# Residual and shared-expert adds of the later tiles on VectorE instead of GpSimd, in a fused cross-attention and mixture-of-experts kernel

**Profile.** One profiled execution on the slowest core, in us unless ns is written; L12 is line 12 of the kernel. 1 busy time (PEld: TensorE's weight loads), 2 busy tenths in 40 slices (PEclk: granted clock), 3 DMA queues, 4 the chain that ended last, 5 costly groups with the idle time before them and its releaser, 6 DMA issues.

```text
span 842.5 us, 17143 instructions
## 1 busy us (share of the span) xinstructions
PE 775.2 (92%) x4685; PEld 697.3 (83%) x4694; DVE 437.4 (52%) x931; ACT 304.4 (36%) x592; POOL 520.5 (62%) x377
## 2 busy tenths in 40 slices
PE   4678799989698889999999999999999999999994
PEld 3665687876576789999999999999999999999993
DVE  5989697878777344334333333433343343333434
ACT  1467346477341223322233333223333322323330
POOL 1332677486676888340788554485884387888480
PEclk9897999999899999999999999999999999999998
DMA  8476249992233446252466445256556256999898
GB/s 296 133 275 240 80 144 342 406 358 100 70 128 126 162 139 195 98 182 86 143 192 184 127 157 180 86 179 191 179 179 179 77 188 140 221 220 219 192 211 289
DMA packets 68348, 153.56 MB, mean 182 GB/s; under 512 B 6721, under 2 KB 8769, under 8 KB 68321
## 3 DMA queue, kind: packets, MB, share of 16 engines
q0 software_dynamic: 23888, 70.86, 30.9%
q1 hardware_dynamic: 43280, 80.26, 28.0%
q10 hardware_dynamic: 1152, 2.10, 0.7%
HBM read 85.43 MB, written 67.76 MB: 182 GB/s over the span
## 4 chain that ended last, share of the span: by engine, by line
PE 73%; DVE 14%; POOL 5%; ACT 2%; issue 2%; DMA 2%; SPq 0%; DVEq 0%; ACTq 0%
PE bank L764 38%; PE bank L781 21%; PE bank L1230 4%; POOL dispatched L598 4%; PE bank L772 3%; PE bank L896 2%; DVE onehot L1856 1%; PE bank L789 1%; PE bank L919 1%; PE bank L946 1%; DVE amax L1737 1%; DVE row_max L1784 1%; DVE xa L1781 1%; DMA wa<-in_fside_BxS2xS_dram 1%; POOL wa L581 1%
## 5 line engine op out<-in xcount | busy, mean ns | idle before, releaser
L764 PE MATMUL bank<-ring,xr_hi 128*128 x1264 | 262.5, 330 | 1.6 <-DVE xr_lo L2185 1.6
L764 PEld LDWEIGHTS bank<-ring,xr_hi 128*128 128x128 f32 x1264 | 211.3, 189 | 8.8 <-issue 2.1
L781 PE MATMUL bank<-ring,ht_hi 112*128 (+1 forms) x570 | 181.1, 399 | 4.0 <-ACT spare L1397 2.7
L764 PE MATMUL bank<-ring,xr_lo 128*128 x632 | 153.2, 323 | 0.0
L538 POOL CAST ring<-raw 128x1408 fp32r<-128x1408 f32 x34 | 46.2, 1359 | 138.4 <-PE bank L764 119.4
L1286 ACT ACTIVATE ht_hi<-bank 128x384 fp32r<-128x384 f32 x95 | 46.6, 491 | 227.8 <-PE bank L772 223.8
L781 PEld LDWEIGHTS bank<-ring,ht_hi 112*128 112x128 f32 x570 | 104.4, 189 | 22.8 <-issue 5.2
L2194 DVE TENSOR_TENSOR ht_lo<-bank,ht_hi 128x384 fp32r<-128x384 f32 x79 | 44.1, 558 | 146.6 <-ACT ht_hi L1286 146.6
L781 PE MATMUL bank<-ring,ht_lo 112*128 (+3 forms) x285 | 112.5, 395 | 0.0
L540 POOL TENSOR_TENSOR ring<-raw,ring 128x1408 fp32r<-128x1408 f32 x34 | 110.5, 3249 | 2.8
L2210 DVE TENSOR_SCALAR y_out<-bank,tile_weight 128x512 f32<-128x512 f32 x79 | 59.3, 751 | 100.8 <-PE bank L781 100.8
(11 more groups left out here) (239 smaller groups left out, 1105.2 us busy)
## 6 DMA issues: line engine op xcount, KB each, us to landing
raw<-in_L_ffn_w_routed_dram POOLq DMA_DIRECT2D x32, 704.0 KB, 5.8
x_in<-dispatched SPq DMA_DIRECT2D x79, 264.0 KB, 2.8
expert_out<-zero_rows SPq DMA_DIRECT2D x9, 2304.0 KB, 16.0
expert_out<-y_out SPq DMA_DIRECT2D x79, 256.0 KB, 2.0
raw<-in_L_ffn_w_routed_dram POOLq DMA_DIRECT2D x16, 448.0 KB, 4.2
dispatched<-zero_rows SPq DMA_DIRECT2D x1, 4224.0 KB, 19.6
acc<-in_x_dram SPq DMA_DIRECT2D x4, 1024.0 KB, 11.5
raw<-in_L_ffn_w_routed_dram POOLq DMA_DIRECT2D x16, 256.0 KB, 4.1
```

Of the source, the lines that this page charges most:

```text
L764: last = mm(outs[m], half[:, c * P:(c + 1) * P], ring13(w, slot_at, c, m), start=(c == 0 and half is x_hi and w == HI13), stop=(c == KC - ...
L781: last = mm(into[:, :], half[0:size, c * P:(c + 1) * P], ring2(w, slot_at, c), start=(n == 0), stop=(n == 8))
```

**Starting point.**

| | before |
|---|---|
| time, median of 3 runs | 844.62 us (841.41 to 844.73) |
| profiled execution: time, span | 844.07 us, 842.5 us |
| TensorE busy | 775.2 us (92%) |
| VectorE busy | 437.4 us (52%) |
| ScalarE busy | 304.4 us (36%) |
| GpSimd busy | 520.5 us (62%) |
| granted TensorE clock, mean | 0.975 |

**Task.**

```python
# x: (4, 512, 512) f32; 16 experts, top 4, hidden 352
def reference(...):
    # layer 1: per batch, a quantised gated linear (int8 values, per-row and per-column scales)
    x = x + tanh(g_xattn) * xattn(layernorm(x), w_gate_up, w_down)
    xn = layernorm(x)
    # layer 2: mixture of experts
    scores = sigmoid(xn @ gate_w.T) + gate_b
    weights, indices = top_k(scores, 4);  weights /= weights.sum(-1)
    shared_out = (silu(xn @ w1_shared) * (xn @ w3_shared)) @ w2_shared
    routed_out = sum_k weights[k] * (silu((xn @ w1[e_k]) * (xn @ w3[e_k])) @ w2[e_k])
    return x + tanh(g_ffn) * (shared_out + routed_out)
```

**Change tried.** The residual adds of batches 2 and 3 move from GpSimd to VectorE: the scaled product is written back to its PSUM bank and added to `acc` from there. The gated shared output of tiles 7 to 15 is no longer copied by ScalarE and added by GpSimd: VectorE multiplies by the gate and adds in one instruction, reading PSUM. GpSimd then issues batch 3's 16 scatters without anything between them. Beside this, VectorE writes the choice and the row numbers straight into the arrays that keep them, instead of copying them.

```diff
+        SH_POOL = 7
+        def adds_itself(b):
+            return b >= B - 2
# GpSimd's queue
             scatter(1, 15)
-            for r in range(4):
-                residual(2, r)
             shared_added(1)
...
             fill_first(2)
-            for r in range(4):
-                residual(3, r)
             for j in range(16):
                 scatter(2, j)
-            shared_added(7)
-            shared_added(8)
-            shared_added(9)
-            for j in range(12):
+            for j in range(16):
                 scatter(3, j)
-            shared_added(10)
-            for j in range(12, 14):
-                scatter(3, j)
-            shared_added(11)
-            for j in range(14, 16):
-                scatter(3, j)
-            shared_added(12)
...
-            shared_added(15)
# ScalarE's queue: sh_out_gated(7) to sh_out_gated(15) removed
# VectorE
             def second_out(b, r):
...
+                if adds_itself(b):
+                    step(v.scalar_tensor_tensor(
+                        bank[3 - r % 2][:, :], bank[3 - r % 2][:, :],
+                        small[2]["q_scale"][:, 0, r:r + 1], wscale2[:, :], ALU.mult, ALU.mult))
+                    return
+            def residual(b, r):
+                t = b * ROWS + r
+                settle()
+                v.tensor_tensor(acc_tile(t), bank[3 - r % 2][:, :], acc_tile(t),
+                                ALU.add).then_inc(s["mm_e2"], 1)
+            def shared_added(t):
+                dve.wait_ge(s["sh_y"], t + 1)
+                v.scalar_tensor_tensor(acc_tile(t), bank[7][:, :], gates[:, 1:2], acc_tile(t),
+                                       ALU.mult, ALU.add).then_inc(s["sh_y_e"], 1)
...
-                step(v.tensor_copy(onehot_all[:, bass.ds(b * BE, BE)], onehot[:, :]))
# VectorE's queue
-            for r in range(4):
+            for r in range(0, 4, 2):
                 second_out(2, r)
+                second_out(2, r + 1)
+                residual(2, r)
+                residual(2, r + 1)
             sh_product(6)
...
             second_out(3, 0)
             add_prefix(2)
-            for r in range(1, 4):
+            second_out(3, 1)
+            for r in range(2):
+                residual(3, r)
+            sh_low(8)
+            for r in range(2, 4):
                 second_out(3, r)
-            sh_low(8)
+            for r in range(2, 4):
+                residual(3, r)
             rows(2)
             ln_stats(3, 2)
...
             sh_low(9)
+            shared_added(7)
             sh_product(11)
             sh_low(10)
-            for r in range(4):
+            for r in range(2):
+                normed_low(3, r)
+            shared_added(8)
+            for r in range(2, 4):
                 normed_low(3, r)
             sh_low(11)
+            shared_added(9)
             choose(3)
             weights_and_ranks(3)
             add_prefix(3)
             rows(3)
             sh_product(12)
+            shared_added(10)
             tables()
...
+            shared_added(15)
```

More of the change, by code:

```diff
@@ L134, in flamingo_moe @@
         picked = sb("picked", [P, BE], F32)
-        row_f = sb("row_f", [P, ROWS * TOPK], F32)
         row_u = sb("row_u", [P, ROWS * TOPK], U32)
@@ L669, in _ @@
             fill_first(2)
-            for r in range(4):
-                residual(3, r)
             for j in range(16):
                 scatter(2, j)
-            shared_added(7)
-            shared_added(8)
-            shared_added(9)
-            for j in range(12):
+            for j in range(16):
                 scatter(3, j)
-            shared_added(10)
-            for j in range(12, 14):
-                scatter(3, j)
-            shared_added(11)
-            for j in range(14, 16):
-                scatter(3, j)
-            shared_added(12)
-            shared_added(13)
-            shared_added(14)
-            shared_added(15)
             def first_stage_done():
                 pool.wait_ge(s["sh_h"], TT)
-                pool.wait_ge(s["sh_added"], TT)
+                pool.wait_ge(s["sh_added"], SH_POOL)
                 pool.wait_ge(s["scattered"], 16 * SCATTERS * (B - 1))
@@ L732, in _ @@
             pool.wait_ge(s["out_rows_known"], 1)
-            pool.wait_ge(s["sh_added"], TT)
+            pool.wait_ge(s["sh_added"], SH_POOL)
+            pool.wait_ge(s["sh_y_e"], TT)
             refill(NE, NE % 3, lambda which: None)
@@ L1593, in _ @@
             silu_tables()
-            sh_out_gated(7)
             a2(9)
@@ L1599, in _ @@
                 normed_high(3, r)
-            sh_out_gated(8)
             for r in range(2, 4):
@@ L1605, in _ @@
             scores(3)
-            sh_out_gated(9)
             a1(12)
-            sh_out_gated(10)
             a1(13)
             a2(12)
-            sh_out_gated(11)
             a1(14)
@@ L1614, in _ @@
             a2(14)
-            sh_out_gated(12)
             a1(15)
-            sh_out_gated(13)
             a2(15)
-            sh_out_gated(14)
-            sh_out_gated(15)
             def tile_step(t, k):
@@ L1703, in ln_stats @@
                     dve.wait_ge(x_loaded[b], 16)
+                elif adds_itself(b):
+                    dve.wait_ge(s["mm_e2"], ROWS * b + ROWS)
                 else:
@@ L1809, in gated @@
                 if b and r == 0:
-                    dve.wait_ge(s["x1_done"], ROWS * b)
+                    dve.wait_ge(s["x1_done"], ROWS * min(b, B - 2))
                 v.tensor_tensor(xa2[:, r, :], hid_of(b)[:, r, :], product_bank(b, r)[:, I:2 * I],
@@ L1816, in second_out @@
                     dve.wait_ge(s["wsc_e2"], b + 1)
-                    if b:
+                    if b and not adds_itself(b):
                         dve.wait_ge(s["x1_done"], ROWS * b)
                 dve.wait_ge(s["mm2"], ROWS * b + r + 1)
+                if adds_itself(b):
[3 more added lines that the diff above has]
+                    return
                 v.scalar_tensor_tensor(out2[r], bank[3 - r % 2][:, :],
@@ L1865, in choose, with by_choice @@
                 link(v.tensor_reduce(total4[:, :], top8[:, :, 0:TOPK], AX.X, ALU.add))
+            def by_choice(b):
+                return onehot_all[:, bass.ds(b * BE, BE)]
             def weights_and_ranks(b):
@@ L1885, in weights_and_ranks @@
                 link(v.tensor_tensor(
-                    onehot[:, :].rearrange("p (r k e) -> p r k e", r=ROWS, k=TOPK),
+                    by_choice(b).rearrange("p (r k e) -> p r k e", r=ROWS, k=TOPK),
                     rank[:, :].rearrange("p (r e) -> p r e", r=ROWS).unsqueeze(2).to_broadcast(
@@ L1912, in rows @@
                 settle()
-                link(v.tensor_reduce(row_f[:, :],
+                row_f = row_all[:, bass.ds(b * ROWS * TOPK, ROWS * TOPK)]
+                link(v.tensor_reduce(row_f,
                                      picked[:, :].rearrange("p (j e) -> p j e", e=NE),
@@ L1917, in rows @@
                     dve.wait_ge(s["scattered"], 16 * SCATTERS * b)
-                v.tensor_copy(row_u[:, :], row_f[:, :]).then_inc(s["rows_ready"], 1)
-                link(v.tensor_copy(row_all[:, bass.ds(b * ROWS * TOPK, ROWS * TOPK)],
-                                   row_f[:, :]))
+                v.tensor_copy(row_u[:, :], row_f).then_inc(s["rows_ready"], 1)
             def tables():
@@ L2168, in _ @@
             sh_low(12)
+            shared_added(11)
             more_tables()
@@ L2171, in _ @@
             sh_low(13)
+            shared_added(12)
             sh_low(14)
             sh_product(15)
+            shared_added(13)
             sh_low(15)
+            shared_added(14)
+            shared_added(15)
             def wait_alone():
@@ L2214, in _ @@
             low_rows(0, 0)
-            by_choice = onehot_all[:, :].rearrange("p (j e) -> p j e", e=NE)
+            choices = onehot_all[:, :].rearrange("p (j e) -> p j e", e=NE)
             link(v.tensor_tensor(
-                by_choice, by_choice,
+                choices, choices,
                 row_base[:, :].unsqueeze(1).to_broadcast([P, TT * TOPK, NE]), ALU.mult))
-            link(v.tensor_reduce(out_row_f[:, :], by_choice, AX.X, ALU.add))
+            link(v.tensor_reduce(out_row_f[:, :], choices, AX.X, ALU.add))
             link(v.tensor_tensor(out_row_f[:, :], row_all[:, :], out_row_f[:, :], ALU.subtract))
```

**Estimate beforehand.** VectorE and TensorE were taken to alternate on the critical work until 296 us, then TensorE's tiles. Gains 3.4 + 2.6 + 0.6 + 1.3, losses 1.7, 2.8, 0.3, plus 1 us: about 4.1 us, to 840.5 us (836.0 to 843.5).

**After the run.** New time over old: 1.0068, so slower.

The changed kernel takes 848.91 us (median of 7 runs, 848.08 to 850.16) against 844.62 us: ratio 1.0068, 95% interval 1.0056 to 1.0080. It is slower by 0.7%. Its profiled execution took 849.32 us with a span of 847.7 us, 5.2 us above the span of before.

The account below looks back on a forecast made before the run.

Parts of the forecast that it names:

- A microsecond gained before the first tile load should reach the end: From 296.19 us TensorE runs tile after tile almost without a pause, so time gained or lost earlier should reach the end.
- Batch 3's choice falls from 3.86 to 0.4 us: VectorE's 128x256 comparison in batch 3, beside three GpSimd shared adds: without them about 0.4 us, a gain of 3.4 us.
- Two shared adds out of the scatters, 2.6 us: Batch 3's scatters, 267.3 to 289.5 us, hold two GpSimd adds of 1.3 us; removing them gains 2.6 us.
- Residual adds in batch 2 cost 1.7 us: Batch 2: four VectorE adds at 0.7 us, 2.8 us, partly absorbed by a 1.52 us wait; counted as 1.7 us lost.
- Residual adds in batch 3 cost 2.8 us less 1.3 us for the freed product and conversion: Batch 3: four VectorE adds lose 2.8 us; the row-picking product, 1.30 to 0.43 us, and its conversion gain 1.3 us.
- The nine shared adds cost 0.3 us: Shared adds on VectorE, 6.3 us together, fit mostly into its idle time; 0.3 us counted as lost.
- An even-handed 1.0 us for batch 2's choice: Batch 2's choice, held 7.06 us beside GpSimd's work: freed if moved slightly earlier, less lost if later; 1 us gain counted.
- The steady state of the tiles was taken as unchanged: Second stage, after the first tile load: the forecast has no gain or loss for the time of a tile.
- The strongest way to a slower time: Added VectorE work delays shared products and tables, so TensorE starts tiles late: 11.9 us against 7.9 gained, 848.6 us; slower 0.06.

**Why the prediction was wrong.**

The change was forecast to make the kernel faster, 840.5 us (836.0 to 843.5); it made it slower, 848.91 us. Main cause of the measured outcome: with its shared adds gone, GpSimd starts splitting expert 2's weights 2.1 us earlier, right beside VectorE's instructions that work out the output rows, and these hold up the second tile. The first four tile loads then take 21.9 us instead of 17.6, 4.3 us more. With GpSimd made to wait for the output rows, and nothing else changed, they take 15.6 us and the kernel 843.70 us, against about 848.9 on that chip. Of these 6.2 us, 1.5 are a higher granted clock in the first tile, which is not shown to come from GpSimd.

The forecast put 4.1 us of gain before the first tile load and nothing behind it. In the traces the gain was 1.0 us, 0.7 of it there ahead of every edited instruction; the stall behind it cost 4.3, and a slower steady state 1.9. So even without the stall the kernel is only back at the time of before (843.12 us on that chip): the rest of the forecast gain had gone into residual adds that cost more than was counted, and into the slower steady state.

Point by point:

- **A microsecond gained before the first tile load should reach the end.** This step failed, and it turned the sign. It was read from a TensorE that is almost never idle in the second stage, but a change of who is busy at the handover moved more than the gain: first load 1.0 us earlier, end of the span 5.2 us later. The trace of before held the warning, 40 to 80 us earlier: VectorE's comparisons that make the expert choices of batches 2 and 3 took 7.06 and 3.86 us beside GpSimd's work. The prediction used this for what the change removes, and never asked beside what GpSimd's next work would then fall.
- **Batch 3's choice falls from 3.86 to 0.4 us.** Right: 0.42. With the dropped copy, the way from router result to row numbers took 3.6 us less.
- **Two shared adds out of the scatters, 2.6 us.** Mis-sized: the way from the first scatter's start to the last one's went from 21.99 to 20.58 us, 1.4 us less. The adds are gone, but two scatters take 1.69 and 1.68 us instead of 0.97, where two took 1.35 and 1.07 before. Why was not tried.
- **Residual adds in batch 2 cost 1.7 us.** Mis-sized: to batch 2's normed rows it takes 13.1 us instead of 10.5, 2.7 us more. The eight reads and writes were 0.65 to 0.7 us each, as priced. The prediction named the shared product behind them; what it missed is that the scales of batch 3's weights wait there too, and ScalarE's work on those weights behind that, so that ScalarE makes the standard deviation late and VectorE waits 0.9 us for it before the normed rows.
- **Residual adds in batch 3 cost 2.8 us less 1.3 us for the freed product and conversion.** The freed part came (0.41 us for the product, 0.17 for the conversion instead of 0.70). The cost was larger: from batch 2's products to batch 3's statistics the path grew by 5.6 us in all. In front of batch 3's adds it had grown by 3.2: 2.7 in batch 2, and 0.5 in a stretch where TensorE's granted clock was 0.77 instead of 0.93 (226 to 233 us). So batch 3 adds 2.4 us net instead of 1.5. Its PSUM bank is now free only when the add is done, and TensorE waits 1.9 us for one where it waited 0.2. With the eight adds back on GpSimd and VectorE's queue in its old order, the path took 75.6 us instead of 81.1, and the kernel 843.85 us.
- **The nine shared adds cost 0.3 us.** Near enough: 0.4 us up to batch 3's router result, in the kernel with the residual adds put back, net of two dropped copies.
- **An even-handed 1.0 us for batch 2's choice.** Nothing came: 7.07 us. VectorE's comparison and the GpSimd work beside it both moved by 0.9 us, so they met as before; it took 7.04 to 7.07 us in all five kernels with the change.
- **The steady state of the tiles was taken as unchanged.** Wrong by 1.9 us. The change dropped a 64-byte array, and all arrays behind it moved. Three kernels with the old places (the one before, and two of the changed ones with 64 unused bytes allocated) need 528.7 us from the fourth load to the end, three with the new ones 530.6 to 530.7. The timed runs are too wide to show it; the six traces agree to 0.1 us.
- **The strongest way to a slower time**, all 17 adds on the path and late tables, was not what happened. The tables were ready at 281.0 us, 7.6 us before the last scatter started. That its price of 848.6 us lies next to the measured 848.91 is chance.

The Trainium skill, page "SBUF — State Buffer", section "SBUF: two separate sides", says that VectorE and GpSimd share a pair of ports that one of them holds alone for a whole instruction while the other blocks; on VectorE's side this concerns operations in a two-port mode, and those with two SBUF inputs against a GpSimd operation that reads SBUF. The traces agree for the product: 3.80 us against 1.22 us with GpSimd idle, its end 1.1 us after that of GpSimd's subtraction, about the product's own time; and GpSimd's cast at 2.10 us instead of 1.36. VectorE's reduction of SBUF stayed at 1.22 us beside that cast.

**What to carry to other kernels.**

When work leaves an engine, write down what that engine does next, when, and beside what: a slot freed is a slot for the next job to move into, and adds that look like waste can be what keeps two engines apart. Here one wait of GpSimd for VectorE's result brought the kernel from about 848.9 to 843.70 us. Where PSUM is read by two instructions instead of one, count the time until the bank is free, not only the instructions. And when an allocation is dropped, look at the period of the steady loop before and after. Compare the granted clock tile by tile as well: part of a saving can be a clock that the edit did not bring.

**What was not expected of the hardware.**

The 64 bytes: dropping the array `row_f`, and so moving the arrays behind it, changed a tile's mean time from 6.710 us to 6.734 us (6.72 and 6.75 in turn). It lies mostly in the projection matmuls, whose means went up by 2 to 4 ns (392 to 396 ns in the most affected form), with the same instructions and the granted clock at 1.00. Allocating 64 unused bytes brought the old values back. Which of the moved arrays matters, and why, stays open.

The small conversion of 128x64 values, with a single SBUF input, was held as hard as the two-input product: 3.05 us instead of 0.20.

Batch 2's comparison of 128x256 values was held through two scale products, two adds and a cast of GpSimd in a row: 7.07 us instead of the 0.42 of batch 3's, though its record starts 0.4 us ahead of the first of them (214.31 and 214.73 us).

The clock of the first tile came out at two levels: 0.71 to 0.72 granted between the first two loads in three of the traces (5.7 to 5.8 us) and 1.00 in the other three (4.3 us), with the same 1.6 us wait of TensorE in front of its first projection in all six. What decides it stays open.
